# Six small changes of order in an attention and mixture-of-experts kernel on eight cores

### What does this kernel compute?

```python
x = x + attn(layernorm(x), Wq, bq, Wk, bk, Wv, bv, Wo, bo, gamma, beta)   # x: (4, 1024, 128)
x = x + moe(layernorm(x), W1, b1, W2, b2, Wr, br)
# attn: 16 heads of 64, softmax over 1024 keys, y = x + ctx @ Wo + bo, then layernorm(y) * gamma + beta
# moe:  8 experts of 128 -> 512 -> 128, relu between; softmax router, top 2, weights rescaled to sum 1
#       out = sum_e routed[e] * (relu(x @ W1[e] + b1[e]) @ W2[e] + b2[e])
```

### What does the change do?

Six pieces. The context of pair 6, first half, is transposed in step 57, not 56. The last row maxima are computed a step sooner, from step 44 on. The low parts of hidden units 11 and 15 are computed by GpSimd, not VectorE. ScalarE's float32 copy of the second half's transposed tokens stands behind the ReLU of the next unit. The last expert's two tiles lie in two PSUM banks (3 + 15 % 2 = 4 and 5), with a semaphore each, so that the first is added while the second is multiplied. The weights' loads are issued after the first half of x has landed.

```diff
-            8: ("ctx", SPLIT, 0), 11: CTX_BEHIND, 16: ("ctx", SPLIT, 1)}.get(g - SPLIT * STEPS)
+            9: ("ctx", SPLIT, 0), 11: CTX_BEHIND, 16: ("ctx", SPLIT, 1)}.get(g - SPLIT * STEPS)
...
-        return MAX_DONE[i] if i < STEPS else min(i + 9 + max(0, min(i - MAX_FASTER, 4)), 8 * PAIRS)
+        return MAX_DONE[i] if i < STEPS else min(i + 9 + max(0, min(i - MAX_FASTER + 1, 5)), 8 * PAIRS)
...
 def hidden_low_by_vector(u):
-    return u % 4 == 3
+    return u % 4 == 3 and u not in (11, 15)
+
+def expert_bank(ge, t):
+    return 5 if ge == 2 * EXPERTS - 1 and t == HT - 1 else 3 + ge % 2
...
         def sync_program(sp):
             for i in range(2):
                 sp.dma_start(xb[:, QT * i:QT * (i + 1), :], dram["x"][:, QT * i:QT * (i + 1), :]).then_inc(s_x[i], 16)
+
+            sp.wait_ge(s_x[0], 16)
             sp.dma_start(stage[:, 0:2, 0:P], dram["w_first"][:, 0:2, 0:P]).then_inc(s_w0, 16)
...
             for a in range(2):
-                sp.wait_ge(s_cb, EXPERTS * (a + 1))
+                if a == 0:
+                    sp.wait_ge(s_cb, EXPERTS)
+                else:
+                    sp.wait_ge(s_last, HT)
...
+                last = ge == 2 * EXPERTS - 1
+                if last:
+                    pe.wait_ge(s_y, 2)
                 for t in range(HT):
-                    o = psum[:, 3 + ge % 2, t * P:(t + 1) * P]
+                    o = psum[:, expert_bank(ge, t), t * P:(t + 1) * P]
                     r = slice(t * P, (t + 1) * P)
-                    pe.matmul(o, hh[:, r], wh, start=(c == 0 and t == 0), stop=False, skip_group_check=True)
+                    pe.matmul(o, hh[:, r], wh, start=(c == 0 and (t == 0 or last)), stop=False, skip_group_check=True)
                     pe.matmul(o, hh[:, r], wl, start=False, stop=False, skip_group_check=True)
                     ins = pe.matmul(o, h_lo[:, u % HBUF, r], wh, start=False, stop=(c == FC - 1),
                                     skip_group_check=True)
+                    if u == SLOTS - 1 and t == 0:
+                        ins.then_inc(s_w2_first, 1)
                 ins.then_inc(s_w2, 1)
...
                 if u == X2_B:
                     x2_high(1)
+                if u == X2_B + 1:
                     x2_full(1)
...
             def add_expert(ge):
                 a, e = divmod(ge, EXPERTS)
-                dve.wait_ge(s_w2, FC * (ge + 1))
+                last = ge == 2 * EXPERTS - 1
+                if not last:
+                    dve.wait_ge(s_w2, FC * (ge + 1))
...
                 for t in range(HT):
                     q = HT * a + t
-                    ins = nc.vector.scalar_tensor_tensor(xb[:, q, :], psum[:, 3 + ge % 2, t * P:(t + 1) * P],
+                    if last:
+                        dve.wait_ge(*((s_w2_first, 1) if t == 0 else (s_w2, FC * (ge + 1))))
+                    ins = nc.vector.scalar_tensor_tensor(xb[:, q, :], psum[:, expert_bank(ge, t), t * P:(t + 1) * P],
                                                          rt[:, q, e:e + 1], xb[:, q, :], ALU.mult, ALU.add)
-                ins.then_inc(s_cb, 1)
+                    if last:
+                        ins.then_inc(s_last, 1)
+                if not last:
+                    ins.then_inc(s_cb, 1)
```

More of the change, by code:

```diff
@@ L273, in build_program @@
                                                                  "routing_stack_ready"))
+        s_w2_first, s_last = sem("last_product_first_tile"), sem("last_expert_added")
         s_ident0, s_ident, s_half = sem("ident_cleared"), sem("ident_ready"), sem("neg_half_ready")
```

### What did one profiled run look like?

How to read it: one execution, slowest core, us unless ns; L and a number is a source line. 1 busy time by engine, 2 the same in 40 slices (tenths; PEclk the granted TensorE clock), 3 DMA queues, 4 the chain that set the end, 5 groups by cost and what they waited for, 6 DMA issues and landing times.

```text
span 234.8 us, 8459 instructions; the slowest of 8 cores (233.2 to 234.8 us)
## 1 busy us (share of the span) xinstructions
PE 226.1 (96%) x3046; PEld 167.9 (71%) x3046; DVE 174.6 (74%) x317; ACT 146.8 (63%) x223; POOL 173.9 (74%) x139
## 2 busy tenths in 40 slices
PE   6988999999999999999999999999999999999995
PEld 6922456666666755666676566788899989889994
DVE  3779659778888788888888889974568758857433
ACT  2376575685676656766856757477635477576771
POOL 6479789997576878497684968896992875866672
PEclk9999999999999999999999999999999999999999
DMA  4976634535507333560710340000000000000000
GB/s 110 259 211 157 159 92 115 181 75 130 181 3 186 83 119 85 119 178 6 179 25 4 95 111 3 0 3 3 3 3 3 4 3 3 0 3 28 3 3 22
DMA packets 11063, 17.32 MB, mean 74 GB/s; under 512 B 2040, under 2 KB 6160, under 8 KB 11024
## 3 DMA queue, kind: packets, MB, share of 16 engines
q1 hardware_dynamic: 10896, 16.77, 27.2%
q10 hardware_dynamic: 128, 0.02, 0.0%
HBM read 7.06 MB, written 0.26 MB: 31 GB/s over the span
## 4 chain that ended last, share of the span: by engine, by line
PE 87%; SPq 2%; issue 2%; ACT 2%; DVE 2%; DMA 2%; ACTq 0%; DVEq 0%; POOL 0%; POOLq 0%
PE psum L549 12%; PE psum L545 11%; PE psum L511 10%; PE psum L588 6%; PE psum L586 6%; PE psum L590 6%; PE psum L487 4%; PE psum L756 3%; PE psum L732 3%; PE psum L757 3%; PE psum L758 3%; PE psum L736 3%; PE psum L733 3%; PE psum L473 2%; PE psum L479 2%
## 5 line engine op out<-in xcount | busy, mean ns | idle before, releaser
L1039 POOL TENSOR_TENSOR probs_lo<-probs 128x1024 f16<-128x1024 f32 x48 | 97.0, 2032 | 31.1 <-ACT probs L886 30.0
L1125 DVE TENSOR_REDUCE mcol<-psum 128x1 f32<-128x1024 f32 x64 | 77.4, 1220 | 11.8 <-PE psum L511 11.5
L886 ACT ACTIVATE probs<-psum 128x1024 f32<-128x1024 f32 x64 | 65.5, 1025 | 31.1 <-PE psum L545 27.3
L586 PE MATMUL psum<-v_ext,probs 128*128 128x65 f16 x512 | 53.7, 192 | 0.0
L588 PE MATMUL psum<-v_ext,probs 128*128 128x64 f16 x512 | 53.7, 195 | 0.0
L590 PE MATMUL psum<-v_ext,probs_lo 128*128 128x65 f16 x512 | 53.5, 191 | 0.0
L586 PEld LDWEIGHTS psum<-v_ext,probs 128*128 128x128 bf16 x512 | 47.8, 97 | 5.7
L588 PEld LDWEIGHTS psum<-v_ext,probs 128*128 128x128 bf16 x512 | 47.6, 97 | 5.5
L590 PEld LDWEIGHTS psum<-v_ext,probs_lo 128*128 128x128 f16 x512 | 47.6, 99 | 0.0
L549 PE MATMUL psum<-q_both,k_stack 128*128 128x512 f16 (+1 forms) x160 | 38.1, 336 | 0.7 <-DMA k_one<-k_nat 0.7
L1057 POOL TENSOR_TENSOR h_lo<-h 128x256 f16<-128x256 f32 x48 | 30.7, 652 | 10.5 <-ACT h L924 9.7
(11 more groups left out here) (124 smaller groups left out, 427.5 us busy)
## 6 DMA issues: line engine op xcount, KB each, us to landing
stage<-late SPq DMA_DIRECT2D x9, 512.0 KB, 5.5
k_stack<-k_nat SPq DMA_DIRECT2D x32, 128.0 KB, 2.4
q_both<-q_nat SPq DMA_DIRECT2D x16, 128.0 KB, 2.5
k_one<-k_nat SPq DMA_DIRECT2D x16, 128.0 KB, 2.4
stage<-w_rest SPq DMA_DIRECT2D x3, 384.0 KB, 7.3
q_both<-q_nat SPq DMA_DIRECT2D x16, 64.0 KB, 2.0
xb<-x SPq DMA_DIRECT2D x2, 256.0 KB, 3.3
stage<-w_first SPq DMA_DIRECT2D x3, 128.0 KB, 4.8
```

The lines of the kernel that those rows point to most:

```text
L586: pe.matmul(o, ph, v[:, 0:HEAD + 1], start=(kt == 0 and t == 0), stop=False, skip_group_check=True)
L886: nc.scalar.activation(probs[:, g % RING, :], unit_banks(("scores", g)).rearrange("p a b -> p (a b)"), ACT.Exp, scale=SCALE).then_inc(s_ex ...
L1039: nc.gpsimd.tensor_tensor(probs_lo[:, g % RING, :], p, high_half(p), ALU.subtract).then_inc(s_lop, 1)
L1125: nc.vector.reduce_max(mcol[:, pair % 2, h, t:t + 1], unit_banks(("max", m)), AX.XY).then_inc(s_red, 1)
```

### How fast was the old version?

| | before |
|---|---|
| time, median of 3 runs | 235.92 us (235.55 to 236.41) |
| time of the profiled execution | 236.34 us |
| span of the profiled core | 234.8 us (cores: 233.2 to 234.8) |
| TensorE busy | 226.1 us, 96% |
| VectorE busy | 174.6 us, 74% |
| ScalarE busy | 146.8 us, 63% |
| GpSimd busy | 173.9 us, 74% |
| chain that ended last | TensorE 87%, ScalarE, VectorE, DMA and its issue 2% each |

### What did the forecast say?

TensorE, busy for 96% of the span, was taken to bound the kernel. Gains of 0.65 + 0.15 + 0.17 less 0.2 made about 0.8 us, from 235.9 to 235.1 us, range 234.2 to 235.9.

### Did it help?

Slower: a run takes 0.96% more time than it did.

| | before | after |
|---|---|---|
| time, median (lowest to highest) | 235.97 us (235.37 to 236.72, 11 runs) | 238.55 us (236.4 to 239.69, 11 runs) |
| ratio to before | | 1.0096 (1.0076 to 1.0117), about 2.3 us |
| profiled execution | 236.34 us, span 234.8 | 237.61 us, span 236.0 |
| spans of the cores | 233.2 to 234.8 us | 233.5 to 236.0 us |

The kernel became slower by about 1%; the two medians lie 2.6 us apart, the ratio gives 2.3. The ratios leave out two slow executions, in which one die ran over 1% longer than the other at a lower clock: one of 28 of the kernel before (268.71 us, four cores at a mean clock of 0.82) and one of seven of the kernel before with the wait for x alone (239.88 us).

A forecast was written before the change was run, and what follows sets the result against it.

The forecast's parts named there:

- about 2 us of slack: At the start: the weights, issued 2 us later behind x, have roughly that much slack; the start was put at 0.
- The maxima a step sooner: Last row maxima come a step sooner, closing a TensorE gap; 0.3 us in the words, 0.25 in the sum, won.
- 0.3 us for the maximum column: TensorE's wait for the maximum column, listed in the profile's waits; claimed to go with the sooner last row maxima.
- The context a step on: Contexts transposed a step on no longer cost 0.3 us for the divided context; about 0.4 us with the issue behind.
- Two low parts to GpSimd: Hidden units 11 and 15: VectorE relieved by about 0.7 us, GpSimd late after its root; a loss of 0.2 us.
- the 0.46 us wait for VectorE's sum: A product's wait on TensorE for the VectorE sum, claimed to go as VectorE loses two low parts; 0.46 us won.
- lost at the 19th: First loss: GpSimd's unit 11 low part ready at about 197.35, wanted by TensorE at 197.05; 0.35 us lost.
- lost behind that: Behind the second root, which GpSimd's fifth low part pushes on by as much again; 0.3 to 0.5 us lost.
- Token copies apart: Among the ReLUs: one ReLU comes sooner with the copies apart; a guess of 0.15 us won.
- Two banks for the last sum: At the end: first tile's sum starts three matmuls sooner, 0.17 us goes of 0.61 behind the last matmul.
- six terms: Maxima and context (together 0.65 us won), low parts (0.2 lost), copies (0.15 won), last sums (0.17 won), start (0).
- a way to be wrong: At the start: first pair's weights land after ScalarE wants them; a 1.5 us delay goes through to the end, 236.7 us.

### Why was the prediction wrong?

Forecast were 235.1 us, 0.8 us less than before, in a range of 234.2 to 235.9, with a chance of 0.06 for slower by over 0.3%; the kernel took 238.55 us, 1.0% more than before.

**The main cause is the wait for x ahead of the weights' loads.** The kernel before with that wait alone took 1.0101 times its time (1.0069 to 1.0134), the changed kernel without it 1.0005 times (0.9994 to 1.0016). The prediction held that the weights have about 2 us of slack, and put 0. For the weights that was right: on core 0 ScalarE cast the first of them at 6.64 us (6.81 before) and the second part at 9.57 us (9.65 before), and the first stack copy was issued at 12.90 us (12.98 before). The step that failed is that it looked at the loads that wait and not at the ones behind them. All loads of the start stand in one issue queue, and behind the weights comes one of 512 KB for which nothing is in a hurry. The stack copies of the first pair of heads, which are on the path to the first scores, are issued from 13 us on in both kernels. The issues of core 0, before and then after (start us, us, operation):

```profile
5.36 0.66 SPq L381 DMA_DIRECT2D stage<-late  x1
12.98 1.35 SPq L413 DMA_DIRECT2D q_both<-q_nat  x2
```

```profile
7.61 0.43 SPq L388 DMA_DIRECT2D stage<-late  x1
12.90 1.35 SPq L420 DMA_DIRECT2D q_both<-q_nat  x2
```

The load took 9.7 us to land in both, so it was under way until 15.1 us before and until 17.3 us after: it met the copies in both kernels, but for 2 us longer in the second. The windows of core 0 from 12 to 24 us, before and after (busy time and instructions of PE, PEld, DVE, ACT, POOL; granted clock; DMA share; GB/s), show it:

```profile
12.00:24.00 12.00, 10.63 (x53) 3.52 (x52) 10.60 (x10) 8.12 (x15) 10.58 (x10) 1.00 0.80 210
```

```profile
12.00:24.00 12.00, 9.39 (x46) 3.23 (x44) 9.41 (x9) 7.56 (x14) 10.59 (x10) 0.95 0.90 222
```

The median copy of a k stack on this core landed after 4.0 us instead of 2.4, and TensorE stood 1.27 us for a q stack. With the weights still behind x, but the 512 KB load issued after the copies, the copies landed after 2.7 us and the kernel took 1.0009 times the time before (0.9995 to 1.0023). The Trainium skill, "DMA: Bandwidth & Descriptors", section "Issuing engines are not separate DMA queues", says that DMAs issued by different engines run on the same 16 DMA engines and interleave. In this trace the load and the copies are all issued by SyncE. That they share the DMA engines agrees with it: the DMA share is 0.90 in these 12 us and the copies are 1.6 us slower. Other issuers are not tested here.

**The wait reaches the measured time through the clock.** TensorE waited 1.3 to 1.6 us for a q stack on four of the eight profiled cores. On two of these the granted clock then fell to 0.50, the 1.2 GHz level, and two matmuls took 1.06 us instead of 0.59. Over 11 executions 19 of 88 spans of a core have a lowered mean clock, at 236.5 us on average against 234.2, and the metric takes the slowest of 8: in 10 executions one of the 19 set the time. The prediction did not have the clock at all. Which core is hit changes from one execution to the next: in the profiled one, core 0 waited 1.27 us and lost clock, core 5 waited 1.64 us and kept it. The Trainium skill, "TensorE: Matmul & The Clock Gate", section "What's actually happening", says that a gate sets the clock by how busy the engine has been recently; the runs agree, since without the long waits for the q stack (0.6 us at most is left in the profiled executions) no span was lowered in 20 executions of two kernels (the changed one without the wait for x, and the one with the 512 KB load behind the copies), and one of 80 in a third (without the wait for x and without the earlier maxima). Waits of up to 1.3 us for another copy remained in their profiled executions and left the clock at 1.00, so a wait of this length does not always lower it. No run has the waits without the risk of the lowered clock, but the spans show what each is worth. The two profiled cores that waited 1.5 and 1.6 us and kept the clock ended at 235.4 and 235.5 us, close to the slowest cores of the kernel before. In the 11 executions the slowest core with its clock not lowered took 235.0 us on average, and the slowest core of the kernel before 235.0 as well. The one execution without a lowered core took 236.4 us, within the range of the kernel before. So the wait without the lowered clock hardly shows in the slowest of 8 cores, and nearly the whole 2.3 us come with the lowered cores. An estimate from their mean clock: 0.993 of 236 us leaves out 1.7 us, as on core 0, and 0.985, on four of the 19, leaves out 3.5 us.

**The maxima a step sooner: forecast 0.25 us won** (0.3 us in the words, 0.25 in the sum), **measured 0.97 us lost.** Two things were wrong. The row that said "0.3 us for the maximum column" was a total over the whole span with the time left out. In the timeline of the slowest core before, that wait stands at 20.2 us, where this part of the change does nothing, and it is there after the change too:

```profile
20.21 0.27 PE L518 MATMUL psum<-ident,mcol 128*4 128x128 f32 x1 [0.27 <-DVE mcol L1125]
```

The last row of maxima, from the 53rd to the 55th exponential, takes 4.06 us before, and 4.06 or 4.13 us after, so nothing was won there. And moving work to an earlier step asks for room there. The 0.97 us arise at the 46th and 47th steps: VectorE had a low part of 1.2 us there in both kernels. The change puts one more maximum into these steps, and VectorE then reduced four in a row for 4.61 us, while TensorE waited 0.54 us for a free bank pair and its next scores started 1.1 us later. With the maxima in their old steps again this stretch fell from 22.48 to 21.51 us on every core. The loss is hidden in the result by the other gains: with neither the wait for x nor the earlier maxima the kernel took 0.997 times the time before (0.9951 to 0.999), 0.7 us less.

**The context a step on: forecast 0.4 us won, measured 0.43.** Right: from the 55th to the 59th exponential 6.71 us against 7.14 or 7.15. The wait for the divided context went, and nothing took its place.

**Two low parts to GpSimd: forecast 0.2 us lost, measured 0.15 lost.** The mechanism was right: GpSimd comes out of a root computation late, and the unit put in front makes TensorE wait 0.25 us for its low part, while the 0.46 us wait for VectorE's sum goes. With that part alone the stretch from the 17th to the 31st ReLU took 11.19 us against 11.05 (one profiled execution, the same on all 8 cores). That the total fits so well is partly luck. By the starts of the ReLUs in these traces 0.40 us were lost at the 19th (forecast 0.35), 0.32 came back by the 24th (forecast 0.46), and only 0.07 were lost behind that (forecast 0.3 to 0.5). The prediction's own terms add up to a loss of 0.19 to 0.39 us, and it took the low end.

**Token copies apart: forecast 0.15 us won, measured 0.38.** A guess without a row, too small; 0.38 is the difference between the 11.19 us of that stretch with the low parts alone and its 10.81 us with both; the copies were not run alone.

**Two banks for the last sum: forecast 0.17 us won, measured 0.24**, from the last ReLU to the end, 4.82 us against 5.06.

So the stages behind the start sum to +0.97 - 0.43 + 0.03 + 0.15 - 0.38 - 0.24 = +0.10 us, and the changed kernel without the wait for x was measured 0.1 us above before. Four of six terms were within 0.25 us of the measured ones. Of the two that were not, the start decided the result, and the maxima used up what the other parts had won. The prediction also named a way to be wrong: weights that land too late for ScalarE, at 236.7 us. That is the right part of the change with the wrong mechanism.

### What carries over to other kernels?

When a load is held back, follow everything that stands behind it in the same queue to the place where it will now be under way, and ask what small transfer on the critical path it meets there; a big load that nobody waits for belongs behind such transfers. A total in a list of waits has no time: look up when the wait happens before a change is credited with it, and before work is moved to an earlier step, look at what the engine that has to do it is doing in that step. With the slowest of many cores as the metric, a TensorE wait of more than a microsecond can cost more than its own length again through the clock (1.27 us of wait and 1.7 us of clock on one core here), on a core that changes from run to run.

### What did the runs show of the hardware?

TensorE, at 1.00 of its clock up to 22 us, was granted 0.50 for a while after a wait of 1.27 us (core 0, busy 1.19 of the 2 us from 20 to 22, clock 0.71 from 22 to 24 and 0.50 from 24 to 26) and one of 1.64 us (core 1, clock 0.54 and 0.61 in the same windows), although waits of 1.48 and 1.64 us on cores 4 and 5 of the same execution left it at 1.00. The half clock was granted while TensorE already had work again: on core 0 it was busy for all of the 2 us from 24 to 26.

Copies of 128 KB between SBUF tiles, issued while a 512 KB load was under way, landed after 4.1 to 5.1 us (core 0, the first six after the change); the same copies landed after 2.6 to 3.0 us when no such load was issued ahead of them.
